# Two states of one group scaled by ScalarE and transposed, instead of multiplied by diagonals of B, in a Mamba scan on 8 cores

## The edit

In group 3 the first two of the four states (`BY_SCALE = 2`) are injected as group 1 is: ScalarE makes `scaled_shared` from `dtuT` and columns of B, with 8 activations of 128x128 a chunk, and TensorE transposes them. The other two states of the group stay with the diagonals. ScalarE does this at the end of the group 0 step of the same chunk, in all 8 stages, the seventh too. The diagonals of group 3 get half as large, the columns of B are loaded in two parts and in the seventh stage too.

```diff
+SHARED_GROUP, BY_SCALE = 3, 2
+DIAG_ROWS = tuple(slice(g * GROUP + (BY_SCALE if g == SHARED_GROUP else 0), (g + 1) * GROUP) for g in DIAG_GROUPS)
+DIAG_STATES = tuple(rows.stop - rows.start for rows in DIAG_ROWS)
+SHARED_AHEAD = 3
...
-            diag_b = [late.sb(f"diag_b{i}", [P, GROUP * NT, P]) for i in range(DIAGONALS)]
-            b_columns = [late.sb(f"b_columns{h}", [P, GROUP * NT]) for h in range(HALVES)]
+            diag_b = [late.sb(f"diag_b{i}", [P, DIAG_STATES[i] * NT, P]) for i in range(DIAGONALS)]
+            scaled_shared = late.sb("scaled_shared", [P, BY_SCALE * NT, P])
+            b_columns = [late.sb(f"b_columns{h}", [P, (GROUP + BY_SCALE) * NT]) for h in range(HALVES)]
...
             def load_columns(v):
-                if v == STATE_ONLY:
-                    return
...
+                for part in COLUMN_ROWS:
...
             def load_diagonals(v, i):
...
-                part = slice(i * GROUP * NT, (i + 1) * GROUP * NT)
+                part = slice(sum(DIAG_STATES[:i]) * NT, sum(DIAG_STATES[:i + 1]) * NT)
...
             def inject(u, k, states):
...
                 for n in states:
                     made = GROUP * step(u, k) + n
+                    shared = g == SHARED_GROUP and n < BY_SCALE
                     if g == SCALED_GROUP:
                         pe.wait_ge(scaled_made, GROUP * (EC * outputs(u) + c) + n + 1)
+                    elif shared:
+                        pe.wait_ge(shared_made, BY_SCALE * (EC * u + c) + n + 1)
                     pe.wait_ge(scan_done, made - GROUP + 1)
                     for t in range(NT):
                         to = slot[n][:, t * P:(t + 1) * P]
                         if g == SCALED_GROUP:
                             i = pe.transpose(to, scaled[:, n * NT + t, :], ident[:])
+                        elif shared:
+                            i = pe.transpose(to, scaled_shared[:, n * NT + t, :], ident[:])
                         else:
-                            i = pe.matmul(to, dtuT[:, t, c * P:(c + 1) * P], diag_b[DIAG_GROUPS.index(g)][:, n * NT + t, :],
-                                          start=True, stop=True)
+                            b = DIAG_GROUPS.index(g)
+                            col = (n - GROUP + DIAG_STATES[b]) * NT + t
+                            i = pe.matmul(to, dtuT[:, t, c * P:(c + 1) * P], diag_b[b][:, col, :], start=True, stop=True)
...
+            def scale_shared(v, c):
+
+                act.wait_ge(dtuT_made, EC * v + c + 1)
+                act.wait_ge(columns_loaded, 32 * (v + 1))
+                if EC * v + c > 0:
+                    w, d = divmod(EC * v + c - 1, EC)
+                    await_pe_injection(act, w, NG * d + SHARED_GROUP)
+                for n in range(BY_SCALE):
+                    for t in range(NT):
+                        col = (GROUP + n) * NT + t
+                        i = act.activation(scaled_shared[:, n * NT + t, :], dtuT[:, t, c * P:(c + 1) * P], ACT.Copy,
+                                           scale=b_columns[v % 2][:, col:col + 1])
+                    i.then_inc(shared_made, 1)
...
+                    if chunk_group(k)[1] == SHARED_GROUP - SHARED_AHEAD:
+                        scale_shared(u, chunk_group(k)[0])
```

More of the change, by code:

```diff
@@ L44 @@
 DIAGONALS = len(DIAG_GROUPS)
+SHARED_GROUP, BY_SCALE = 3, 2
+COLUMN_ROWS = (slice(SCALED_GROUP * GROUP, (SCALED_GROUP + 1) * GROUP),
+               slice(SHARED_GROUP * GROUP, SHARED_GROUP * GROUP + BY_SCALE))
+DIAG_ROWS = tuple(slice(g * GROUP + (BY_SCALE if g == SHARED_GROUP else 0), (g + 1) * GROUP) for g in DIAG_GROUPS)
+DIAG_STATES = tuple(rows.stop - rows.start for rows in DIAG_ROWS)
 AHEAD = 3
+SHARED_AHEAD = 3
 SOFTPLUS_PARTS = (slice(0, 1), slice(1, EC))
@@ L253, in build @@
         slot, ysum, work = bank[0:4], bank[4:6], bank[6:8]
-        diag_rows = nc.dram_tensor("diag_rows", [P * (DIAGONALS * GROUP * TOK + 1)], F32).ap()
+        diag_rows = nc.dram_tensor("diag_rows", [P * (sum(DIAG_STATES) * TOK + 1)], F32).ap()
         bc_rows = [nc.dram_tensor(f"bc_rows{h}", [2 * STATES, TOK], F32).ap() for h in range(HALVES)]
@@ L350, in build @@
         spread_loaded, vector_inject_made = sem("spread_loaded"), sem("vector_inject_made")
-        columns_loaded, scaled_made = sem("columns_loaded"), sem("scaled_made")
+        columns_loaded, scaled_made, shared_made = sem("columns_loaded"), sem("scaled_made"), sem("shared_made")
         b_loaded, diag_b_loaded = sem("b_loaded"), [sem(f"diag_b_loaded{i}") for i in range(DIAGONALS)]
@@ L540, in load_columns @@
             def load_columns(v):
-                if v == STATE_ONLY:
-                    return
-                sp.wait_ge(columns_loaded, 16 * outputs(v))
+                sp.wait_ge(columns_loaded, 32 * v)
                 if v >= 2:
                     sp.wait_ge(scaled_made, GROUP * EC * outputs(v - 1))
-                rows = bc_rows[v % 2][SCALED_GROUP * GROUP:(SCALED_GROUP + 1) * GROUP, :].rearrange("n (b p) -> p n b", p=P)
-                sp.dma_start(b_columns[v % 2][:].rearrange("p (n b) -> p n b", b=NT), rows,
-                             allow_slow_non_contiguous=True).then_inc(columns_loaded, 16)
+                    sp.wait_ge(shared_made, BY_SCALE * EC * (v - 1))
+                at = 0
+                for part in COLUMN_ROWS:
+                    n = part.stop - part.start
+                    rows = bc_rows[v % 2][part, :].rearrange("n (b p) -> p n b", p=P)
+                    sp.dma_start(b_columns[v % 2][:, at * NT:(at + n) * NT].rearrange("p (n b) -> p n b", b=NT), rows,
+                                 allow_slow_non_contiguous=True).then_inc(columns_loaded, 16)
+                    at += n
             def load_spread():
@@ L559, in store_zeros @@
                 sp.wait_ge(diag_b_zero, 1)
-                rows = diag_rows[0:P * DIAGONALS * GROUP * TOK].rearrange("(p n) -> p n", p=P)
+                rows = diag_rows[0:P * sum(DIAG_STATES) * TOK].rearrange("(p n) -> p n", p=P)
+                n = sum(DIAG_STATES) * TOK // DIAGONALS
                 for i in range(DIAGONALS):
-                    sp.dma_start(rows[:, i * GROUP * TOK:(i + 1) * GROUP * TOK], flat(diag_b[-1])).then_inc(zeros_stored, 16)
+                    sp.dma_start(rows[:, i * n:(i + 1) * n], flat(diag_b[0])[:, 0:n]).then_inc(zeros_stored, 16)
             def load_raw_pieces():
@@ L578, in store_diagonals @@
                         sp.wait_ge(diag_b_loaded[i], 16 * v)
-                at = diag_rows.rearrange("(p q) -> p q", p=P)[:, 0:DIAGONALS * GROUP * TOK]
+                at = diag_rows.rearrange("(p q) -> p q", p=P)[:, 0:sum(DIAG_STATES) * TOK]
                 at = at.rearrange("p (n b x) -> p n b x", b=NT, x=P)[:, :, :, 0]
-                for i, g in enumerate(DIAG_GROUPS):
-                    rows = bc_rows[v % 2][g * GROUP:(g + 1) * GROUP, :].rearrange("n (b p) -> p n b", p=P)
-                    sp.dma_start(at[:, i * GROUP:(i + 1) * GROUP, :], rows,
+                for i, part in enumerate(DIAG_ROWS):
+                    rows = bc_rows[v % 2][part, :].rearrange("n (b p) -> p n b", p=P)
+                    first = sum(DIAG_STATES[:i])
+                    sp.dma_start(at[:, first:first + DIAG_STATES[i], :], rows,
                                  allow_slow_non_contiguous=True).then_inc(diag_stored, 16)
@@ L589, in load_diagonals @@
                     await_pe_injection(sp, v - 1, STEPS - NG + DIAG_GROUPS[i])
-                part = slice(i * GROUP * NT, (i + 1) * GROUP * NT)
-                rows = diag_rows[0:P * DIAGONALS * GROUP * TOK].rearrange("(p n x) -> p n x", p=P, x=P)
+                part = slice(sum(DIAG_STATES[:i]) * NT, sum(DIAG_STATES[:i + 1]) * NT)
+                rows = diag_rows[0:P * sum(DIAG_STATES) * TOK].rearrange("(p n x) -> p n x", p=P, x=P)
                 sp.dma_start(diag_b[i][:], rows[:, part, :]).then_inc(diag_b_loaded[i], 16)
@@ L750, in start_sums @@
                 if u == 0 and c == 1:
-                    pe.wait_ge(columns_loaded, 16)
+                    pe.wait_ge(columns_loaded, 32)
                     for i in range(DIAGONALS):
@@ L1067, in scale_by_b @@
                 act.wait_ge(dtuT_made, EC * v + c + 1)
-                act.wait_ge(columns_loaded, 16 * (outputs(v) + 1))
+                act.wait_ge(columns_loaded, 32 * (v + 1))
                 if v == STATE_ONLY + 1 and c == 0:
@@ L1317, in take_first_columns @@
                 for t in range(NT):
-                    rows = first_rows(t, slice(RANK + SCALED_GROUP * GROUP, RANK + (SCALED_GROUP + 1) * GROUP))
-                    to = b_columns[0][:].rearrange("p (n t) -> p n t", t=NT)[:, :, t]
-                    dve.tensor_scalar(to, rows, 1.0, None, ALU.mult).then_inc(columns_loaded, 16 // NT)
+                    at = 0
+                    for part in COLUMN_ROWS:
+                        rows = first_rows(t, slice(RANK + part.start, RANK + part.stop))
+                        n = part.stop - part.start
```

(14 more changed lines are left out.)

## What the kernel has to compute

```python
xdb = jnp.einsum('ble,re->blr', u, xpw)
dt_in, Bm, C = jnp.split(xdb, [DT_RANK, DT_RANK + D_STATE], axis=-1)
dt = jax.nn.softplus(jnp.einsum('blr,er->ble', dt_in, dtw) + dtb)
A = -jnp.exp(A_log)
def step(h, inp):
    dt_t, B_t, C_t, u_t = inp
    dA = jnp.exp(dt_t[..., None] * A)
    h = dA * h + (dt_t * u_t)[..., None] * B_t[:, None, :]
    return (h, jnp.einsum('ben,bn->be', h, C_t))
_, ys = lax.scan(step, h0, xs)
y = jnp.moveaxis(ys, 0, 1) + u * Dp
```

## Baseline

| What | Before |
|---|---|
| time, median of 3 runs | 1114.34 us (1114.28 to 1115.02) |
| profiled execution, span of the slowest core | 1112.0 us |
| spans of the 8 cores | 1106.4 to 1112.0 us |
| TensorE matmul busy | 982.3 us (88%) |
| VectorE busy | 846.9 us (76%) |
| ScalarE busy | 806.6 us (73%) |
| GpSimd busy | 556.4 us (50%) |
| mean granted TensorE clock, core 1 | 0.941 |

### Profiler output for the unedited kernel

How to read it: one execution, slowest core, us unless ns; L and a number is a source line. 1 busy time by engine, 2 the same in 40 slices (tenths; PEclk the granted TensorE clock), 3 DMA queues, 4 the chain that set the end, 5 groups by cost and what they waited for, 6 DMA issues and landing times. The chain is left out here.

```text
span 1112.0 us, 16914 instructions; the slowest of 8 cores (1106.4 to 1112.0 us)
## 1 busy us (share of the span) xinstructions
PE 982.3 (88%) x6224; PEld 792.3 (71%) x6224; DVE 846.9 (76%) x936; ACT 806.6 (73%) x1536; POOL 556.4 (50%) x191
## 2 busy tenths in 40 slices
PE   5879989998999899998999899994869769889997
PEld 2467678867787688757887679764755348788886
DVE  3797699877978598869988698869954579985414
ACT  5876986788857985888858887685498998932532
POOL 1066557754676377643865477543731017890000
PEclk9899999998999899998999899986989889999999
DMA  6700137002520337002600336001663163086000
GB/s 176 189 4 1 4 77 234 1 4 40 145 83 1 28 93 212 1 4 39 214 15 1 46 112 175 2 3 39 191 226 114 22 149 117 6 251 189 1 1 20
DMA packets 66131, 89.84 MB, mean 81 GB/s; under 512 B 46400, under 2 KB 52800, under 8 KB 59264
## 3 DMA queue, kind: packets, MB, share of 16 engines
q1 hardware_dynamic: 62384, 77.20, 26.4%
q0 software_dynamic: 3664, 11.53, 3.5%
HBM read 85.58 MB, written 3.26 MB: 80 GB/s over the span
## 5 line engine op out<-in xcount | busy, mean ns | idle before, releaser
L1507 POOL TENSOR_TENSOR hx<-hx,c_all 128x2048 f32<-128x2048 f32 x84 | 381.9, 4549 | 101.1 <-DVE hx L1373 97.3
L807 PEld LDWEIGHTS bank<-diag_b,dtuT 128*128 128x128 f32 x2048 | 263.9, 209 | 52.3 <-issue 48.7
L807 PE MATMUL bank<-diag_b,dtuT 128*128 128x128 f32 x2048 | 271.8, 294 | 32.8 <-DVE hlast L1365 17.5
L1373 DVE TENSOR_TENSOR_SCAN hx<-hx,hlast,bank 128x512 f32<-128x512 f32 x192 | 230.8, 1262 | 51.1 <-PE bank L807 40.9
L1494 POOL TENSOR_TENSOR hx<-dtu,b_all 128x2048 f32<-128x2048 f32 x31 | 141.3, 4557 | 244.2 <-DVE hx L1401 96.0
L776 PE MATMUL bank<-ident,hx 128*128 128x128 f32 x1792 | 220.3, 277 | 17.5 <-POOL hx L1507 17.5
L776 PEld LDWEIGHTS bank<-ident,hx 128*128 128x128 f32 x1792 | 203.6, 143 | 31.8 <-POOL hx L1507 23.3
L1129 ACT ACTIVATE hx<-dt,aneg 128x512 f32<-128x512 f32 x336 | 213.6, 711 | 0.1
L1373 DVE TENSOR_TENSOR_SCAN hx<-hx,bank 128x512 f32<-128x512 f32 x144 | 165.0, 1202 | 52.5 <-PE bank L807 38.7
L1077 ACT ACTIVATE scaled<-dtuT,b_columns 128x128 f32<-128x128 f32 x448 | 133.8, 390 | 0.2
L1129 ACT ACTIVATE bank<-dt,aneg 128x512 f32<-128x512 f32 x112 | 74.7, 685 | 29.6 <-DVE hx L1373 29.6
(11 more groups left out here) (150 smaller groups left out, 1281.6 us busy)
## 6 DMA issues: line engine op xcount, KB each, us to landing
c_all<-bc_rows SPq DMA_DIRECT2D x28, 1024.0 KB, 11.5
diag_b<-diag_rows SPq DMA_DIRECT2D x14, 1024.0 KB, 7.1
b_all<-bc_rows SPq DMA_DIRECT2D x8, 1024.0 KB, 16.7
c_all<-h_dram SPq DMA_DIRECT2D x8, 1024.0 KB, 6.1
h_True<-h_dram POOLq DMA_DIRECT2D x2, 4096.0 KB, 21.9
win<-w_in_dram SPq DMA_DIRECT2D x4, 1024.0 KB, 12.0
c_all<-w_dram SPq DMA_DIRECT2D x3, 1024.0 KB, 10.3
w_True<-w_dram POOLq DMA_DIRECT2D x3, 1024.0 KB, 15.2
```

The source lines that it names most:

```text
L807: i = pe.matmul(to, dtuT[:, t, c * P:(c + 1) * P], diag_b[DIAG_GROUPS.index(g)][:, n * NT + t, :], start=True, stop=True)
L1373: dve.tensor_tensor_scan(buf[:, n, :], buf[:, n, :], slot[n][:], start, ALU.mult, ALU.add).then_inc(scan_done, 1)
L1507: pool.tensor_tensor(buffer(u, k)[:], buffer(u, k)[:], c_all[g][:], ALU.mult).then_inc(hc_pool, 1)
```

## Measured

The edit cost 5.2% of the run time.

The kernel got slower: 1176.81 us (median of 5 runs; 1166.47 to 1204.28) against 1114.34 us (1113.76 to 1115.16), a ratio of 1.052 with a 95% interval of 1.049 to 1.055. The prediction was 1128 us, range 1114 to 1144 us.

What follows compares the result with a forecast made beforehand. No single engine bounds the stages; ScalarE comes closest in the seventh. 8 us there plus 11 us in the other seven, less 0.6 us from TensorE and perhaps 4 us from smaller loads: net 14 us, 1128 us, range 1114 to 1144.

Steps and rivals of the forecast that it cites:

- The price of the work: ScalarE, all eight stages: 256 added activations of 0.30 us each, 76 us in all, 9.6 us a stage.
- The seventh stage: ScalarE comes closest to being the bound there; 8 of the 9.6 us added were counted on the path.
- The other seven stages: 67 us on a ScalarE with 22% idle: most fits, a sixth gets through as ordered lumps of 2.4 us, 11 us.
- What comes back from TensorE's side: TensorE keeps as many instructions; 256 change from products with diagonals to transposes and give back 0.6 us.
- smaller loads of diagonals: VectorE's waits for the products with diagonals: perhaps 4 us given back.
- The way to the other side: VectorE's 40.9 us idle before second-half scans is largely diagonals' load, ScalarE's idle time takes all new work: about 1108 us.

## Afterwards

### Why the prediction was wrong

**The main cause.** ScalarE's four lumps of 2.4 us a stage were put, in three cases, right ahead of an eviction that TensorE waits for, so that they lengthened the chain of work rather than filling idle time: in a middle stage by 2.7 us (0.75 of it a slower clock), 1.5 us and 1.0 us. The changed kernel took 1176.8 us, and about 1155 us on cores whose clock was left alone. With the scalings left out and all of TensorE's changes kept it took 1106.8 us; with the scalings kept and the transposes turned back into products 1166.6 us. With the same 256 scalings, but three lumps of four moved (two of them to places where ScalarE had waited), undisturbed cores took 1116 to 1121 us, and a middle stage 123.2 us against 129.2 us in the changed kernel and 124.1 us before.

**The price of the work: right.** The forecast was 256 activations of 0.30 us, 76 us. The profile shows 77.9 us busy.

**The seventh stage: right.** The forecast let 8 of 9.6 us of scaling onto the path because ScalarE came closest to being the bound there. The stage grew from 114.5 to 122.3 us on core 3, 7.8 us. Without the scalings it took 112.0 us, so they cost 10.3 us, all of their length, and TensorE's side gave back 2.5; moving three lumps of four brought it no lower than 121.2 us.

**The other seven stages: this step failed.** The forecast had 67 us of work meet a ScalarE with 22% idle and let a sixth through, 11 us. These stages lost 36.6 us net on core 3 (5.6 in the first, 5.1 in each of the second to sixth, 5.6 in the eighth), and 41.5 us against the kernel without scalings. The prediction did say that the lump stands in an ordered list ahead of the evictions that TensorE waits for; but it then sized the loss by the idle share instead of looking up what stands behind each lump. The timeline before the change had the answer for the worst of them: the eviction of `xdb` started at 494.27 us, just as ScalarE's decays ended, TensorE's projection followed at 495.14 us, and the scan sat idle for 7.26 us until the injections behind it. An engine that is idle for 22% of a stage had no idle time at all from 480.6 us to that eviction. Putting 2.44 us there moved the scan by 2.86 us. With this lump alone left out, the core compared took 1128.8 us instead of 1155.6; with it one step later and nothing left out, 1134.6 us. In the eighth stage the lump that stood one step later met another eviction, for which TensorE waited 6.41 us instead of 1.80; with three lumps moved this stage took 97.3 us, without scalings 91.1.

**What comes back from TensorE's side: right in sign, wrong in size and in its reason.** The forecast held that TensorE keeps as many instructions and gets back 0.6 us, since 16 transposes take 1.91 us and 16 instructions of products 1.95 us; smaller loads of diagonals were to give 4 us. But a product is two such instructions and a transpose one: TensorE had 256 instructions fewer, and 8 transposes took 1.04 us where 8 products took 1.95: by this estimate 29 us less work in all. Of this 6 to 8 us reached the time: the kernel without scalings took 1106.8 us (ratio 0.993), and turning the transposes back into products, with the smaller loads kept, made the median core slower by 8 us (1162.2 against 1154.1 us). For the smaller loads next to nothing is left: in a middle stage all of TensorE's changes gave back 1.0 us, and the transposes alone were worth 0.9.

**The way to the other side.** The forecast's contrary case, 1108 us, needed the smaller load of diagonals to pay and ScalarE's idle time to take the work. The kernel without work on ScalarE did take 1106.8 us, but mostly by the transposes and not by the loads, so that the time agrees by luck. The second half held in the middle stages only once the lumps had been moved.

**What the prediction did not have: the clock.** Two effects. TensorE spent more time at 1.2 GHz, 175 us instead of 119 on core 3. Without the scalings it was 138 us, so 37 of the 56 us came with the scalings and the other 19 with TensorE's side. In the step behind the worst lump this makes 0.75 us, four matmuls taking 3.67 instead of 2.92 us. That agrees in kind with the Trainium skill, "TensorE: Matmul & The Clock Gate", section "What's actually happening", which says that the gate passes clock pulses by how busy TensorE has been. And pairs of cores at a granted clock of 0.81 put the slowest core of the median execution, 1175.0 us, some 20 us above its undisturbed neighbours (1153.1 to 1155.7 us). This is a third of the measured loss, and the runs don't settle what sets it off.

### What to carry to other kernels

An engine's idle share says nothing of where in its ordered list there is room. Before giving work to a second engine, look up in the timeline which instruction stands right behind the place, who waits for it and whether the engine waits ahead of it: a lump ahead of an eviction at the head of a chain cost its full length each time (2.4 us of scaling, 2.7 us a stage), the same lump ahead of a wait cost nothing. Look it up for every kind of stage: the place that was free in the middle stages stood ahead of another eviction in the eighth. Where an engine is close to its limit, as ScalarE in the seventh stage (99.7 of 114.5 us), no place tried was free and the amount decided. And count the instructions on both sides of an exchange: a float32 product was two instructions on TensorE, a transpose one.

### What the runs showed of the hardware

ScalarE does not pass over a wait or a long instruction to reach a ready eviction behind it: in the changed kernel the eviction of `xdb` started at 513.50 us, when the 2.44 us of scaling ended, although its producer on TensorE (L718, from 505.72 us for 3.60 us) had been done since 509.3 us. The Trainium skill, "PSUM — Partial Sum Buffer", section "Engine vs sequencer instructions", says that "ScalarE/VectorE/GpSimdE queues are strict FIFO"; this trace agrees.

In the changed kernel's profiled execution a granted clock of 0.81 was held on cores 0 and 1 from 620 to 778 us with short breaks, while the six other cores went on at 1.00 outside their own stretches at half clock; core 1 lost 17 us to core 3 by it. In other executions it was another pair, or several. The Trainium skill, "TensorE: Matmul & The Clock Gate", section "Seeing it yourself", tells of a peak-current limit that takes the whole die to 13/16 (81.2%) soon after a third core begins dense matmuls. The level agrees with the 0.81 measured here. The extent does not: in this execution eight cores worked alike and only one pair went down, for about 150 us.

A float32 product of 128x128 is two matmul instructions on TensorE and a transpose of 128x128 one: 1.95 us for eight products, 1.04 us for eight transposes, at full clock.

Equal work has nearly equal times: step 1 of the middle stages takes, on core 3, 10.18 us in four kernels of the table and 8.71 to 8.72 us in the other three, on different chips; on cores 2 and 7 the same steps take 10.06 to 10.24 and 8.64 to 8.73 us. Comparing step by step therefore finds a change of a microsecond that the total would blur.
